# Attention over 37-token images: 64 rows per image side in P times V, with filled spaces

## The diff under test

The multiplication by V takes 64 rows of each side instead of 37. The spaces of P are set to zero once, by one GpSimd instruction, so the added keys weigh nothing. The spaces of Vc are filled with copies of rows of V, by 8 more transfers in SyncE's queue, which stand behind the copies of the second tile and ahead of those of the third; each moves 27 partitions by two image pairs by 1024 values (27 x 2 x 4 KB, 221 KB). The first multiplication by V waits for them too. The transposes take all 128 columns of P as their weights instead of 101, and ScalarE copies all 128 partitions of the result.

```diff
+                if i == 1:
+                    for side in range(2):
+                        gap = slice(64 * side + SEQ, 64 * side + 64)
+                        for b in range(0, BLOCKS, 2):
+                            sp.dma_start(Vc[gap, b:b + 2, :], Vt[0:64 - SEQ, 0:2, :]).then_inc(vc_ready, 16)
...
+            pool.wait_ge(wv_ready, 2)
+            pool.wait_ge(wv_late, 2)
+            pool.memset(probs[:, :].rearrange("p (b k) -> p b k", k=64)[:, :, SEQ:64], 0.0).then_inc(gaps_ready, 1)
...
-                act.activation(PT[0:ROWS, h, :].rearrange("p (b k) -> p b k", b=BLOCKS), blocks(T_BANK[h][0:ROWS, :]),
+                act.activation(PT[:, h, :].rearrange("p (b k) -> p b k", b=BLOCKS), blocks(T_BANK[h][:, :]),
...
+                        pe.wait_ge(gaps_ready, 1)
                     for k in range(4):
-                        c = slice(128 * k, 128 * k + ROWS)
-                        last = nc.tensor.transpose(T_BANK[h][0:ROWS, c], P[j % 2][h][0:ROWS, c], ident[0:ROWS, 0:ROWS])
+                        c, keys = slice(128 * k, 128 * k + ROWS), slice(128 * k, 128 * k + 128)
+                        last = nc.tensor.transpose(T_BANK[h][:, c], P[j % 2][h][0:ROWS, keys], ident[0:ROWS, 0:ROWS])
...
-                    pe.wait_ge(vc_ready, 16 * VALUE_COPIES)
+                    pe.wait_ge(vc_ready, 16 * (VALUE_COPIES + BLOCKS))
...
-                        at = slice(64 * part, 64 * part + SEQ)
+                        at = slice(64 * part, 64 * part + 64)
```

More of the change, by code:

```diff
@@ L203, in vit_block @@
         consts_ready, mask_ready = sem("consts_ready"), sem("mask_ready")
-        ones_ready, zeros_ready = sem("ones_ready"), sem("zeros_ready")
+        ones_ready, zeros_ready, gaps_ready = sem("ones_ready"), sem("zeros_ready"), sem("gaps_ready")
         xwh_done, xw_ready, weights0_done = sem("xwh_done"), sem("xw_ready"), sem("weights0_done")
```

## What the kernel has to compute

```python
h = tokens(x)                                   # (16, 37, 256)
q, k, v = W_Q n + b_Q, W_K n + b_K, W_V n + b_V # n = layernorm(h)
s = where(tril, q k^T / sqrt(64), -100000)      # per image and head, 37 x 37
p = softmax(s, axis=-1)
z = p v
h = h + W_O z + b_O
h = h + ffn(layernorm(h))                       # ternary weights, relu
```

## The kernel as it stood

| | before |
|---|---|
| time of the profiled execution | 119.26 us |
| span in the profile | 117.5 us |
| TensorE (PE) busy | 113.6 us, 97% |
| VectorE (DVE), ScalarE (ACT), GpSimd (POOL) busy | 84.7, 66.6, 63.5 us |
| share of PE in the chain that ended last | 96% |
| of it multiplication by V (L1049), transposes of P (L1032), scores (L1018) | 7%, 5%, 5% |
| granted TensorE clock | 1.0 |

### One profiled run, no edit

How to read it: one execution, slowest core, us unless ns; L and a number is a source line. 1 busy time by engine, 2 the same in 40 slices (tenths; PEclk the granted TensorE clock), 3 DMA queues, 4 the chain that set the end, 5 groups by cost and what they waited for, 6 DMA issues and landing times.

```text
span 117.5 us, 4228 instructions
## 1 busy us (share of the span) xinstructions
PE 113.6 (97%) x1735; PEld 106.6 (91%) x1735; DVE 84.7 (72%) x219; ACT 66.6 (57%) x147; POOL 63.5 (54%) x91
## 2 busy tenths in 40 slices
PE   6999999999999999999999999999999999999990
PEld 6999998779868899999999999999999999999990
DVE  0859879659969657888887979787967888134282
ACT  4468844786326455767676766446230149975640
POOL 5100293899053565669876989846003046998000
PEclk9999999999999999999999999999999999999999
DMA  3999999997645520000000000000000000000014
GB/s 103 314 379 389 417 425 434 415 348 149 172 112 128 134 71 0 6 6 0 6 6 0 6 0 6 6 0 8 0 6 0 0 6 0 0 0 6 3 45 162
DMA packets 3947, 12.52 MB, mean 107 GB/s; under 512 B 914, under 2 KB 1545, under 8 KB 3416
## 3 DMA queue, kind: packets, MB, share of 16 engines
q1 hardware_dynamic: 3730, 11.78, 28.5%
q10 hardware_dynamic: 198, 0.47, 1.9%
HBM read 9.21 MB, written 0.61 MB: 84 GB/s over the span
## 4 chain that ended last, share of the span: by engine, by line
PE 96%; DVE 1%; issue 0%; DVEq 0%
PE bank L994 24%; PE bank L1070 12%; PE bank L903 12%; PE bank L866 10%; PE bank L1120 8%; PE bank L1135 8%; PE bank L1049 7%; PE bank L1032 5%; PE bank L1018 5%; PE bank L911 3%; PE bank L878 2%; DVE late L846 1%; PE bank L946 1%; PE bank L1085 0%; DVE ones L591 0%
## 5 line engine op out<-in xcount | busy, mean ns | idle before, releaser
L994 PE MATMUL bank<-xn_hi,wqk_hi 128*128 128x296 f32 x64 | 20.6, 321 | 0.0
L316 POOL TENSOR_TENSOR rs<-ve,power 128x1 f32<-128x1 f32 (+1 forms) x10 | 6.0, 605 | 26.2 <-DVE ve L637 26.2
L994 PE MATMUL bank<-xn_hi,wqk_lo 128*128 128x296 f32 x64 | 19.1, 299 | 0.0
L994 PE MATMUL bank<-xn_lo,wqk_hi 128*128 128x296 f32 x64 | 19.1, 299 | 0.0
L362 POOL TENSOR_TENSOR probs<-probs,rinv 128x296 f32<-128x296 f32 x16 | 12.6, 790 | 7.5 <-DVE rinv L779 7.1
L357 POOL TENSOR_TENSOR SM<-SM,top 128x296 f32<-128x296 f32 x16 | 10.6, 682 | 5.4 <-DVE top L768 5.4
L994 PEld LDWEIGHTS bank<-xn_hi,wqk_hi 128*128 128x128 f32 x64 | 12.0, 188 | 0.8 <-DVE xn_lo L675 0.2
L333 POOL TENSOR_TENSOR wqk_lo<-wqk_sb,wqk_hi 128x512 fp32r<-128x512 f32 x8 | 10.3, 1284 | 4.3 <-ACT wqk_hi L517 4.1
L498 ACT ACTIVATE z_hi<-bank,cols 128x296 fp32r<-128x296 f32 x16 | 7.3, 506 | 8.7 <-PE bank L1049 8.6
L994 PEld LDWEIGHTS bank<-xn_lo,wqk_hi 128*128 128x128 f32 x64 | 12.1, 189 | 0.0
L731 DVE TENSOR_SCALAR qk<-bank,cols 128x296 f32<-128x296 f32 x16 | 8.0, 502 | 5.6 <-PE bank L994 5.5
(11 more groups left out here) (93 smaller groups left out, 321.0 us busy)
## 6 DMA issues: line engine op xcount, KB each, us to landing
xw_sb<-in_xw SPq DMA_DIRECT2D x6, 424.0 KB, 6.0
w_sb<-in_w SPq DMA_DIRECT2D x2, 1024.0 KB, 12.2
wqk_sb<-in_wqk SPq DMA_DIRECT2D x1, 1536.0 KB, 17.3
Vc<-Vt SPq DMA_DIRECT2D x11, 128.0 KB
wv_sb<-in_wv SPq DMA_DIRECT2D x2, 512.0 KB, 7.6
wo_sb<-in_wo SPq DMA_DIRECT2D x1, 1024.0 KB, 21.2
wqk_sb<-in_wqk SPq DMA_DIRECT2D x1, 512.0 KB, 8.3
out<-late SPq DMA_DIRECT2D x4, 128.0 KB, 1.7
```

The lines of the kernel that those rows point to most:

```text
L994: last = mm(J_BANK[half][:, 0:HALF], a[:, w], b[:, k, tok], start=(m == 0), stop=(m == len(terms) - 1))
```

## Timing with the edit

Slower: a run takes 9.0% more time than it did.

The kernel after takes 130.2 us (median of 4 runs, 129.42 to 131.08) beside 119.89 us before: a ratio of 1.0896, with a 95% interval from 1.0854 to 1.0938. It is slower by 9%.

The account below looks back on a forecast made before the run. TensorE was taken to bound the kernel, its chain of waits 96% its own work. 119.7 + 3 (wait for the transfers into Vc) + 0.7 (transposes) - 0.7 (product by V) gave about 122.8 us, range 119.8 to 125.6 us.

Parts of the forecast that it names:

- Slower, through SyncE's queue and the first product by V: TensorE waits about 3 us before its first multiplication by V for transfers into Vc; chance of over 1% slower 0.73.
- Eight issues at 0.7 us, 5.6 us: SyncE's queue: eight more transfers in its middle cost 8 times 0.7, some 5.6 us.
- About 1 us of it into idle gaps of the queue: SyncE's queue: idle gaps take up about 1 us of the new issues, so the last issue ends near 46.4 us.
- 1 to 2 us from the last issue to its landing: Last transfer into Vc: needs about 1 to 2 us to land after its issue, giving 47.9 us.
- Nothing for the clock: TensorE's clock: the prediction's sum has no term for it.
- Nothing for ScalarE: ScalarE: the prediction's sum has no term for it.
- Gain of the product and loss of the transposes cancel: TensorE: multiplying by V gains 0.7 us in all, transposes with 27 more weight columns lose 0.7 us.
- The way to the other side: TensorE: denser V products save 1.4 us, SyncE's slack avoids waits: 119.0 or 118.3 us; chance of over 1% faster 0.10.

## Review

### Why the prediction was wrong

The main cause: eight more transfers, put into the middle of SyncE's queue, delay the copies of V behind them, and the first product by V waits for all of them. Added alone to the kernel before, they took it from 119.42 to 131.16 us; with the rest of the change but without them the kernel took 119.2 us. In the changed kernel TensorE stood for 8.0 us ahead of that product.

**Slower, through SyncE's queue and the first product by V: right.** The prediction named this wait as what is left of the change, and it is where the time went. Its size, about 3 us for a measured 8.0 us, was wrong, and with it the time: 122.8 us was forecast, 125.6 us at most, and 130.2 us came.

**Eight issues at 0.7 us, 5.6 us: the step that failed.** They took 9.6 us. The price was the mean over copies of 4 to 128 KB, the new transfers carry 216 KB (221,184 bytes) each, and only the first three were issued at that price (0.70 to 0.81 us); the next five took 1.12 to 1.81 us, and the first two copies behind them 1.54 and 1.32 us. With as many rows but 64 bytes of each, an issue took 0.82 us in the mean and the wait was 5.0 us: this much belongs to eight more places in the queue, and 3.0 us to the bytes. The traces show this much of how: with transfers of 27 and of 26 rows the core's rate stood at 175 and 184 GB/s, and in both an issue took over 1.2 us in the mean. What sets that rate is open.

**About 1 us of it into idle gaps of the queue: wrong.** The 13 copies behind the new transfers had been issued without a pause before the change (31.56 to 41.77 us), so there was nothing to fill. Even with 64 bytes a row, when the eight were issued in 6.5 us, the last issue began 7.0 us later than before the change. The last issue was over at 52.4 us instead of the forecast 46.4 us.

**1 to 2 us from the last issue to its landing: right.** It was 1.6 us, and the copy landed at 53.95 us.

**Nothing for the clock: a missing term.** TensorE's clock was granted in full before. In the hole it fell to half, 1.2 instead of 2.4 GHz, and the stage from the first product to the next transposes took 4.87 us instead of 3.48 us. With the hole filled by other multiplications the clock stayed at 2.4 GHz and the stage took 3.47 us. In the profiled execution the hole of 8.0 us thus cost 9.4 us. In the kernel with the transfers alone the lower clock lasted longer: from the first product to the second it took 8.91 us instead of 5.93 us.

**Nothing for ScalarE: a missing term.** It issues copies of V as well, and three of them took 3.75 us instead of 1.96 us beside the larger transfers; TensorE waited 0.8 us for what ScalarE did next. With 64 bytes a row the three took 1.91 us and this wait was gone.

**Gain of the product and loss of the transposes cancel: right in the sum, wrong in both terms.** Each was put at 0.7 us. Measured, the product takes 0.95 us for 0.96 us, and the transposes 0.63 us for 0.66 us; the kernel with all of this but without the transfers has a ratio of 0.9975 (0.9946 to 1.0003). For the product, the page "TensorE: Matmul & The Clock Gate" of the Trainium skill, section "LDWEIGHTS (loading the stationary operand)", has the load of the weights go by the columns and not by the rows; the trace agrees, 37 and 64 rows at the same 64 columns being 0.01 us apart. By that rule the transposes, with 27 more columns of weights, would be expected to lose time, and here they didn't: their weight loads show a median of 141 ns with 128 columns and of 169 ns with 101. Why is open.

**The way to the other side**, a denser product with a queue that has slack, had neither of its two conditions: the product took 0.95 us for 0.96 us, and TensorE waited 8.0 us.

### What to carry to other kernels

A transfer that is put into an in-order queue is paid by whatever waits for the last transfer behind it: count the issues, read how much slack the last landing has before its reader starts, and expect an issue's price to rise with the bytes once a few are under way (here from 0.7 to as much as 1.8 us), in a second queue that issues then as well. Filling the spaces of a tile so that a matmul takes more rows bought nothing here; the columns were unchanged. A hole in TensorE's work has to be priced with the slower work behind it, here 1.4 us in one profile and 3.0 us in another.

### What the runs showed of the hardware

- From 36 to 40 us, while the new transfers ran, the core's transfers moved 175, 184 and 129 GB/s with 27, 26 and 25 rows of 8 KB, at a DMA share of 0.59, 0.78 and 0.38. The packets show how a transfer is divided: against the kernel before, 27 rows add 4235 - 3947 = 288 packets, 36 a transfer, 27 of data and 9 more; 26 rows add 312, 39 a transfer; 25 rows add 240, 30 a transfer. The page "DMA: Bandwidth & Descriptors" of the Trainium skill, section "Why a DMA increments its semaphore by 16 and not by 1", has the number of engines as the largest one up to 16 that divides the rows, each of which writes the semaphore once; the traces agree, with 9, 13 and 5.
- Large transfers issued by one engine slowed the issues of another: three of ScalarE's took 3.75 us instead of 1.96 us, and 1.91 us when the transfers carried 64 bytes a row.
- After a hole the clock came back sooner in some runs than in others. With the transfers alone (37 rows) the stage behind the hole took 6.01 us, in the kernel after (64 rows) 4.87 us, with 64 bytes a row (64 rows) 5.49 us, and with 25 rows in the transfers (37 rows in the product) 5.53 us; the kernel after itself had runs with a mean clock of 0.973 and of 0.96. No run here isolates the reason.
